# A cross-attention and graph-node kernel: the first probabilities of each score block are turned in their own score bank, the next scores wait for that copy, and the order lists are new

## The chip, the cores and the metric

The kernel runs on one core of one Trainium2 chip. The metric is the device time of one execution in microseconds (us), and the median over several executions is what counts. TensorE (PE) multiplies matrices and transposes, VectorE (DVE) and ScalarE (ACT) work on vectors and read PSUM, GpSimd (POOL) works on vectors in SBUF, and SyncE (SP) issues every DMA of this kernel.

## The reference

The input x has 32 sequences of 128 rows of 256 numbers. First comes a cross-attention with 16 heads of 16, behind a layer norm of x, with its keys and values from a context of the same size, and with a band mask of 64 to each side:

```
x = x + tanh(g_xattn) * (softmax(mask(q k^T / 4)) v @ Wo^T + bo)      q from layernorm(x), k and v from the context
```

Then comes a graph of six nodes behind another layer norm. Node c has 8 heads of 32. Its three inputs are earlier nodes, each taken through an edge matrix:

```
q = ew[c,0] * (nodes[c-1] @ We[eq] + be[eq])          k, v likewise, from nodes up to five steps back
nodes[c] = act_w[c] * (softmax((q Wq)(k Wk)^T / sqrt(32)) (v Wv) @ Wo) + q
x = x + tanh(g_ffn) * (layernorm(nodes[5]) * ln_g + ln_b)
```

## The kernel before, in words

**Tiling.** The 32 sequences are worked on in pairs, 256 tokens at a time. Two pairs are under way together as the two chains z = 0 and z = 1. Eight jobs (ITERS) of two chains make the 32 sequences. In a job each chain passes stage 0, the cross-attention, stages 1 to 6, the nodes, and stage 7, the last output. A step is written `kind part/z stage`, so `T1/02` is the transpose of part 1 of chain 0 in stage 2, `q/10` the cross-attention queries of chain 1.

**Weights.** The projections need an edge matrix times Wq, Wk or Wv. These 18 products (36 halves on TensorE) are made once, in the first job, between the other steps. Each weight is kept as a high float32r part, made by ScalarE, and a rest, made by VectorE; every projection is 8 matmuls with the high part of its input (line 883 or 898) and 4 with the rest of it (line 889 or 903). The finished weights of nodes go to DRAM and are fetched again in later jobs. `PREP_AT` says before which step of each engine each piece is made, `SP_STEPS` when its parts are fetched and stored.

**A score block.** Four heads' scores of four (half, sequence) pairs fill the four PSUM banks `ps_score` (scores, `S`, line 1038; in the cross-attention line 1028 lays the mask first). A node stage has one such block per chain, the cross-attention two. Each bank is one unit, 128 x 512 probabilities:

- `X` (soft): VectorE takes the negated row maximum (line 852), ScalarE makes four exponentials with their row sums (line 703).
- `D` (scale): VectorE inverts the sums (line 857), GpSimd multiplies (line 622).
- `T` (turn_p): TensorE transposes the four tiles into the one bank `ps_turn` (line 1048), VectorE copies them into `probs_t` (line 864).
- `M` (mix): when all units are copied, TensorE multiplies with the values into `ps_out` (line 1065), ScalarE (line 712) and VectorE (line 795, `R`) take the two parts of the result.

With `TURN_BANKS = 1` a unit's transpose waits for the copy of the unit before it, whichever block that is in. The scores of the next block wait for the last exponentials of the block before. Two banks `ps_proj` serve all projections in turn. A `qh`, `v` or `node_out` is taken by ScalarE (lines 657 and 695), a `k` by VectorE (line 847); `turn` (line 979) transposes a normalized input, which `cross_out`, the statistics (line 810), a GpSimd power (line 598) and the normalization (line 828) come ahead of.

**Order.** Nothing is scheduled at run time. `ORDERS` holds one list per engine, and each engine works through it once for every job. Steps in AHEAD belong to the next job, so the cross-attention of chain 0, and the preparing steps of that of chain 1, run beside the last nodes of the job before. An engine waits at its next step until every semaphore of it is there, with everything behind it in its list. SyncE has its own list of fetches and stores. At the start it issues, one after another, the small tables, a context and an input, four cross weights, the mask and the identity, three broadcast rows (`rows`, line 569), the first weight product's parts, and the second chain's context and input; VectorE waits for all seven constants ahead of its first work on them (lines 739 to 744).

```
need(*at("scaled", Step("scale", z, st.stage, st.part, st.job)))
        if u >= TURN_BANKS:
            need(*at("pt_ready", of_unit("turn_p", u - TURN_BANKS)))
        for i in range(G):
            last = nc.tensor.transpose(ps_turn[u % TURN_BANKS][:, i * P:(i + 1) * P], probs[:, u % PROBS, i, :], ident[:])
```

## Time and profile before

| | |
|---|---|
| median of 3 executions | 1651.18 us (1650.13 to 1653.77) |
| the profiled execution | 1653.04 us, span 1651.0 us |
| PE busy | 1490.9 us, 90% of the span |
| DVE, ACT, POOL busy | 1126.9, 1092.9, 665.7 us |
| mean granted TensorE clock | 0.978 |

A span runs from the first to the last instruction. PE busy counts a matmul from its start to its modelled end, and consecutive ones overlap a little, so what TensorE could still save is first of all the time in which it sits idle, and the time in which it runs at a lower granted clock. In a row of the timeline the bracket at its end says how long the engine sat idle ahead of it and what ended that. A value of 1.00 of the granted clock is 2.4 GHz, 0.50 is 1.2 GHz.

### The profile page before, as it was taken

What the parts mean: (1) busy time and instruction counts of PE and PEld (TensorE: products, weight loads), DVE (VectorE), ACT (ScalarE), POOL (GpSimd) and SP (SyncE); (2) the same over time, 40 slices, a digit from 0 to 9 for tenths busy, and PEclk for the clock granted to TensorE, in tenths of its full rate; (3) what the DMA queues carried; (4) which work ended last, traced back from release to release, by engine and by line L of the source; (5) the groups of instructions that cost most, each with busy time, mean ns of one, the idle gap of its engine ahead of it and who ended that gap; (6) DMA issues with size and microseconds to landing.
All of it is one profiled execution on the core that took longest, in us unless ns stands there. A gap on an engine that the chain in (4) does not pass through costs nothing.

```text
span 1651.0 us, 44941 instructions
## 1 busy us (share of the span) xinstructions
PE 1490.9 (90%) x17376; PEld 1347.5 (82%) x17376; DVE 1126.9 (68%) x2598; ACT 1092.9 (66%) x4968; POOL 665.7 (40%) x647
## 2 busy tenths in 40 slices
PE   5899999799988999889997999889998999979996
PEld 4688888689877898789986898768987889868985
DVE  5665667766677676766676666776677766776664
ACT  3666677567765676666776677657776677766774
POOL 2332244434453344533444334443445334353333
PEclk9999999999999999999998999999999999999998
DMA  6423433034311423123321343213341233212310
GB/s 186 166 72 141 140 117 108 22 103 129 120 58 56 128 79 122 52 82 106 116 85 39 97 138 93 85 46 106 102 135 52 59 116 112 82 40 91 108 60 14
DMA packets 54851, 155.49 MB, mean 94 GB/s; under 512 B 6384, under 2 KB 15216, under 8 KB 54640
## 3 DMA queue, kind: packets, MB, share of 16 engines
q1 hardware_dynamic: 54640, 152.63, 29.0%
q8 instruction: 138, 2.26, 0.6%
q14 instruction: 73, 0.60, 0.1%
HBM read 132.68 MB, written 19.92 MB: 92 GB/s over the span
## 4 chain that ended last, share of the span: by engine, by line
PE 73%; DVE 11%; ACT 9%; issue 4%; POOL 2%; DMA 0%; SPq 0%; POOLq 0%; ACTq 0%; DVEq 0%
PE ps_proj L883 21%; PE ps_turn L1048 12%; PE ps_proj L889 10%; PE ps_score L1038 9%; PE ps_out L1065 7%; PE ps_proj L898 6%; ACT probs L703 5%; DVE neg_max L852 3%; PE ps_proj L903 3%; DVE probs_t L864 3%; PE ps_score L1028 2%; PE ps_proj L913 2%; DVE normed_x L828 1%; ACT qh_t L657 1%; ACT node_t L657 1%
## 5 line engine op out<-in xcount | busy, mean ns | idle before, releaser
L622 POOL TENSOR_TENSOR probs<-probs,inv_sum 128x512 f32<-128x512 f32 x512 | 531.9, 1041 | 928.2 <-DVE inv_sum L857 927.8
L703 ACT ACTIVATE probs<-ps_score,neg_max 128x128 f32<-128x128 f32 x2048 | 723.4, 397 | 246.5 <-DVE neg_max L852 244.8
L703 ACT ACTIVATION_READ_ACCUMULATOR probs<-ps_score,neg_max 128x1 f32 x2048 | 487.1, 238 | 0.0
L864 DVE COPY probs_t<-ps_turn 128x512 f32<-128x512 f32 x512 | 349.5, 683 | 177.4 <-PE ps_turn L1048 176.1
L852 DVE TENSOR_REDUCE neg_max<-ps_score 128x4 f32<-128x512 f32 x512 | 337.1, 679 | 97.7 <-PE ps_score L1038 97.1
L1048 PE MATMUL ps_turn<-ident,probs 128*128 128x128 f32 x2048 | 325.1, 282 | 73.1 <-POOL probs L622 36.2
L1048 PEld LDWEIGHTS ps_turn<-ident,probs 128*128 128x128 f32 x2048 | 231.1, 143 | 115.7 <-POOL probs L622 92.3
L883 PE MATMUL ps_proj<-node_t,w_in 128*128 128x256 f32 x1536 | 227.8, 290 | 19.7 <-ACT node_t L657 15.6
L883 PEld LDWEIGHTS ps_proj<-node_t,w_in 128*128 128x128 f32 x1536 | 195.9, 189 | 32.2 <-issue 22.1
L1038 PEld LDWEIGHTS ps_score<-k_t,qh_t 32*128 32x128 f32 x4096 | 133.0, 195 | 39.2 <-issue 39.2
L1038 PE MATMUL ps_score<-k_t,qh_t 32*128 32x128 f32 x4096 | 157.2, 292 | 6.8 <-ACT qh_t L657 6.7
L857 DVE RECIPROCAL inv_sum<-row_sum 128x4 f32<-128x4 f32 x512 | 87.7, 173 | 74.4 <-ACT probs L703 71.2
L657 ACT ACTIVATE qh_t<-ps_proj,b_node 128x256 f32<-128x256 f32 x224 | 97.4, 505 | 53.1 <-PE ps_proj L889 52.4
L712 ACT ACTIVATE o_t<-ps_out,b_node 128x256 fp32r<-128x256 f32 x192 | 83.4, 506 | 68.1 <-PE ps_out L1065 68.1
L889 PE MATMUL ps_proj<-node_t,w_in 128*128 128x256 f32 x768 | 123.6, 283 | 0.0
L883 PE MATMUL ps_proj<-node_t,w_out 128*128 128x256 f32 x768 | 116.9, 295 | 0.0
L883 PE MATMUL ps_proj<-o_t,w_out 128*128 128x256 f32 x768 | 112.6, 288 | 0.0
L898 PE MATMUL ps_proj<-w_in,node_t 128*128 128x256 f32 x768 | 112.3, 288 | 0.0
L883 PEld LDWEIGHTS ps_proj<-node_t,w_out 128*128 128x128 f32 x768 | 98.0, 190 | 14.0 <-issue 13.1
L889 PEld LDWEIGHTS ps_proj<-node_t,w_in 128*128 128x128 f32 x768 | 105.5, 189 | 0.0
L1065 PE MATMUL ps_out<-probs_t,v_row 128*32 128x128 f32 x3072 | 104.6, 277 | 0.8 <-DVE probs_t L864 0.8
L786 DVE SCALAR_TENSOR_TENSOR node_t<-ps_proj,b_node,node_t 128x256 fp32r<-128x256 f32 x160 | 69.8, 478 | 44.6 <-ACT node_t L657 44.6
(110 smaller groups left out, 1868.1 us busy)
## 6 DMA issues: line engine op xcount, KB each, us to landing
w_in<-w_in_dram SPq DMA_DIRECT2D x126, 512.0 KB, 3.8
w_out<-w_out_dram SPq DMA_DIRECT2D x84, 512.0 KB, 4.2
w_in_dram<-w_in SPq DMA_DIRECT2D x18, 512.0 KB, 4.6
w_out_dram<-w_out SPq DMA_DIRECT2D x12, 512.0 KB, 4.7
ctx_t<-ctx_t_dram SPq DMA_DIRECT2D x16, 256.0 KB, 4.4
x_in<-x_dram SPq DMA_DIRECT2D x16, 256.0 KB, 2.9
out_dram<-result SPq DMA_DIRECT2D x16, 256.0 KB, 2.2
probs_t<-we_t_dram SPq DMA_DIRECT2D x13, 256.0 KB, 4.8
```

Source lines behind the costliest of these rows:

```text
L622: nc.gpsimd.tensor_tensor(p, p, bcast(inv_sum[:, u % 4, :], G, SEQ), ALU.mult).then_inc(signal["scaled"], 1)
L657: last = nc.scalar.activation(out[:, h, :], ps[:, h * TOK:(h + 1) * TOK], ACT.Identity, bias=bias[:, h:h + 1])
L703: last = nc.scalar.activation(probs[:, u % PROBS, i, :], ps_score[j][:, i * SEQ:(i + 1) * SEQ], ACT.Exp, bias=neg_max[:, u % 4, i:i + 1], ...
L852: nc.vector.tensor_reduce(neg_max[:, u % 4, :], ps_score[j][:].rearrange("p (i k) -> p i k", i=G), AX_X, ALU.max, negate=True).then_inc(si ...
L857: nc.vector.reciprocal(inv_sum[:, u % 4, :], row_sum[:, u % 4, :]).then_inc(signal["inv_ready"], 1)
L864: nc.vector.tensor_copy(probs_t[z][:, st.part].rearrange("p i q -> p (i q)"), ps_turn[number(st) % TURN_BANKS][:]).then_inc(signal["pt_rea ...
L883: nc.tensor.matmul(ps[:, half * TOK:(half + 1) * TOK], w[:, i, k, half * P:(half + 1) * P], src[:, HIGH, k, :], start=(start and half == 0 ...
L889: last = nc.tensor.matmul(ps[:, half * TOK:(half + 1) * TOK], w[:, HIGH, k, half * P:(half + 1) * P], src[:, REST, k, :], start=False, sto ...
L898: nc.tensor.matmul(ps[:, b * D:(b + 1) * D], src[:, HIGH, k, b * SEQ:(b + 1) * SEQ], w[:, i, k, :], start=(b == 0 and n == 0), stop=False, ...
L1038: last = nc.tensor.matmul(ps_score[j][:, i * SEQ:(i + 1) * SEQ], qh_t[z][rows_j, half, own_seq], k_t[z][rows_j, e, half, own_seq], start=( ...
L1048: last = nc.tensor.transpose(ps_turn[u % TURN_BANKS][:, i * P:(i + 1) * P], probs[:, u % PROBS, i, :], ident[:])
L1065: last = nc.tensor.matmul(ps_out[32 * j:32 * j + 32, i * SEQ:(i + 1) * SEQ], v, probs_t[z][:, G * e + j, i, :], start=(e == 0), stop=(e == ...
```

## The change

The unit with part 0 (and part 4 in the cross-attention) of each block is transposed into its own bank, `ps_score[0]`, instead of into `ps_turn`. `ps_turn` serves the other three. The scores of the next block wait for the copy of that unit beside the last exponentials. All four engines' lists are new, and the cross-attention starts with part 0 instead of part 4. In the "pe" list `T0` and `T1` mostly stand next to each other; the scores and transposes of the cross-attention, `v/00`, `keys/00`, `turn/00` and `v/16` stand elsewhere. The weight products are made in the order in which TensorE first uses them, at other steps. At the start the three rows are fetched last, have a semaphore of their own, and are scaled with the ninth piece of weight; the constants, a context and an input come ahead of the four cross weights. `split` waits for the last readers of the split context.

```diff
 ORDERS = {
     "pe": """
-        S1/10 cross_out/01 T4/10 turn/01 T5/10 S0/10 T6/10 k/01 T7/10 qh/01 T0/10 T1/10 T2/10 S0/01 T3/10 M/10 T0/01
-        cross_out/11 v/01 T1/01 k/02 T2/01 turn/11 T3/01 qh/11 k/11 M/01 S0/11 edge/02 node_out/02 k/12 T0/11 qh/02
-        T1/11 v/11 T2/11 S0/02 T3/11 v/02 M/11 edge/12 T0/02 node_out/12 T1/02 qh/12 k/04 T2/02 S0/12 T3/02 k/03
...
-        node_out/16 T1/06 qh/16 T2/06 keys/00 T3/06 S0/16 M/06 edge/07 last_out/07 T0/16 turn_back/07 q/00 T1/16
-        S1/00 T2/16 keys/10 T3/16 v/00 M/16 T4/00 turn/10 edge/17 T5/00 S0/00 T6/00 v/10 T7/00 last_out/17 T0/00
-        T1/00 T2/00 turn_back/17 T3/00 q/10 M/00
+        S0/10 cross_out/01 T0/10 T1/10 S1/10 turn/01 T2/10 k/01 T3/10 qh/01 T4/10 T5/10 T6/10 T7/10 S0/01 M/10
+        cross_out/11 v/01 T0/01 k/02 T1/01 turn/11 T2/01 k/11 T3/01 qh/11 M/01 S0/11 v/11 edge/02 node_out/02 k/03
+        T0/11 T1/11 qh/02 k/12 T2/11 S0/02 T3/11 v/02 M/11 edge/12 T0/02 node_out/12 T1/02 k/04 qh/12 v/00 T2/02
+        S0/12 T3/02 v/12 M/02 edge/03 node_out/03 T0/12 T1/12 qh/03 v/13 T2/12 S0/03 T3/12 k/13 M/12 edge/13
...
+        node_out/16 T1/06 qh/16 T2/06 turn/00 S0/16 T3/06 keys/00 M/06 edge/07 last_out/07 T0/16 T1/16 turn_back/07
+        q/00 T2/16 S0/00 v/16 keys/10 T3/16 T0/00 turn/10 T1/00 M/16 S1/00 T2/00 edge/17 v/10 T3/00 T4/00
+        last_out/17 T5/00 T6/00 turn_back/17 T7/00 q/10 M/00
     """,
     "dve": """
...
+        X0/10 split/00 X1/10 X2/10 cross_out/01 D0/10 X3/10 D1/10 moments/01 D2/10 T0/10 T1/10 D3/10 normalize/01
+        X4/10 X5/10 turn/01 T2/10 D4/10 X6/10 T3/10 D5/10 X7/10 k/01 D6/10 T4/10 T5/10 D7/10 T6/10 T7/10 X0/01 X1/01
...
+        X0/12 T3/02 X1/12 X2/12 D0/12 R/02 D1/12 D2/12 X3/12 node_out/03 T0/12 T1/12 D3/12 T2/12 X0/03 T3/12 X1/03
@@
-for c in range(NODES):
-    ITEMS += [(c, WQH, WIRES[c]["eq"]), (c, WK, WIRES[c]["ek"]), (c, WV, WIRES[c]["ev"]), (c, WQ, None), (c, WO, None)]
+ITEMS += [(c, w, WIRES[c][EDGE_OF[w]] if w in EDGE_OF else None) for c, w in in_order_of_use()]
+ITEM_OF = {(c, w): n for n, (c, w, _) in enumerate(ITEMS)}
@@ PREP_AT
     "pe": """
-        0 0 3 8 13 16 16 18 18 18 19 19 45 45 46 46 62 64 64 64 64 64 77 77 87 87 88 88 99 99 111 111 112 112 112
-        114
+        1 1 4 4 4 4 4 4 5 5 15 15 46 46 57 57 68 68 69 69 76 76 79 79 87 87 110 110 110 110 121 121 121 121 124 124
     """,
@@
+IN_PLACE = 1
+TURNED = [st._replace(kind="turn_p") for st in UNITS if st.part % G >= IN_PLACE]
...
+ROWS_WITH = 8
...
+        def turn_bank(st):
+
+            return ps_turn[TURNED.index(st) % TURN_BANKS] if st in TURNED else ps_score[st.part % G]
@@ SyncE, the start
             load_ctx(0, 0)
-            stage(0)
             load_x(0, 0)
-            stage(1)
-            stage(2)
             sp.dma_start(ident[:], a["ident"]).then_inc(consts_in, 16)
...
+            for n in range(4):
+                stage(n)
+            stage(4)
+            load_ctx(0, 1)
+            load_x(0, 1)
             for i, name in enumerate(("bo", "ln_g", "ln_b")):
-                sp.dma_start(rows[:, i, :], on_all(a[name], D)).then_inc(consts_in, 16)
-            for n in range(3, FIRST_STAGED):
-                stage(n)
-            for z in range(1, CHAINS):
-                load_ctx(0, z)
-                load_x(0, z)
+                sp.dma_start(rows[:, i, :], on_all(a[name], D)).then_inc(rows_in, 16)
@@ VectorE
-            dve.wait_ge(consts_in, 7 * 16)
+            dve.wait_ge(consts_in, 4 * 16)
...
+                if i == ROWS_WITH:
+                    need(rows_in, 3 * 16)
...
                 if st.kind == "split":
                     dve.wait_ge(ctx_loaded[z], 16 * (st.job + 1))
+                    for kind in ("keys", "v"):
+                        if st.job:
+                            need(*at("projected", Step(kind, z, CROSS, 0, st.job - 1)))
@@ TensorE, scores
                     if had:
                         need(*at("exp_done", had._replace(kind="soft", part=G * had.part + G - 1)))
+                        need(*at("pt_ready", had._replace(kind="turn_p", part=G * had.part + IN_PLACE - 1)))
@@ TensorE, turn_p
-                    u = number(st)
+                    u, bank = number(st), turn_bank(st)
                     need(*at("scaled", Step("scale", z, st.stage, st.part, st.job)))
-                    if u >= TURN_BANKS:
-                        need(*at("pt_ready", of_unit("turn_p", u - TURN_BANKS)))
+                    if st in TURNED and TURNED.index(st) >= TURN_BANKS:
+                        need(*at("pt_ready", TURNED[TURNED.index(st) - TURN_BANKS]))
                     for i in range(G):
-                        last = nc.tensor.transpose(ps_turn[u % TURN_BANKS][:, i * P:(i + 1) * P], probs[:, u % PROBS, i, :], ident[:])
+                        last = nc.tensor.transpose(bank[:, i * P:(i + 1) * P], probs[:, u % PROBS, i, :], ident[:])
```

## Rows read from the trace of the kernel before

**Rows 1.** The page: busy time of each engine, share of the span

```profile
PE 1490.9 (90%) x17376; PEld 1347.5 (82%) x17376; DVE 1126.9 (68%) x2598; ACT 1092.9 (66%) x4968; POOL 665.7 (40%) x647
```

**Rows 2.** Waits of TensorE: waiting line, releaser, us in total, times, longest

```profile
PE ps_turn L1048 <- POOL probs L622: 36.2, 42, 2.6
PE ps_turn L1048 <- DVE probs_t L864: 35.2, 49, 0.9
...
PE ps_proj L883 <- ACT node_t L657: 15.6, 31, 0.6
```

**Rows 3.** Windows of one job: length, busy time by engine, PEclk, DMA, GB/s

```profile
683.00:722.00 39.00, 31.19 (x360) 26.54 (x364) 28.48 (x65) 22.10 (x108) 16.89 (x17) 0.91 0.11 32
722.00:842.00 120.00, 115.98 (x1379) 107.99 (x1376) 80.96 (x184) 87.31 (x392) 49.02 (x47) 1.00 0.37 117
842.00:877.00 35.00, 31.22 (x403) 27.52 (x406) 26.84 (x67) 23.25 (x113) 16.56 (x17) 1.00 0.21 68
...
692.00:696.00 4.00, 4.00 (x31) 3.16 (x33) 1.37 (x3) 0.60 (x1) 2.08 (x2) 0.50 0.00 0
...
698.00:706.00 8.00, 6.20 (x73) 5.33 (x72) 5.93 (x14) 6.26 (x34) 4.16 (x4) 1.00 0.00 0
```

**Rows 4.** Timeline of TensorE, cross-attention of chain 1: start, length, idle before

```profile
685.13 1.21 PE L898 MATMUL ps_proj<-w_cross,o_t 128*128 128x256 f32 x8
...
689.01 0.66 PE L1048 MATMUL ps_turn<-ident,probs 128*128 128x128 f32 x4 [2.20 <-POOL probs L622]
691.35 1.12 PE L979 MATMUL ps_proj<-ident,normed_x 128*128 128x128 f32 x4 [1.69 <-DVE normed_x L828]
...
692.97 2.06 PE L1028 MATMUL ps_score<-band_r,ident_r 128*128 128x512 f32 x4
...
702.53 0.63 PE L1048 MATMUL ps_turn<-ident,probs 128*128 128x128 f32 x4 [0.88 <-DVE probs_t L864]
...
707.18 1.96 PE L1065 MATMUL ps_out<-probs_t,v_pad 128*32 128x128 f32 x64 [0.82 <-DVE probs_t L864]
...
721.76 1.17 PE L1038 MATMUL ps_score<-k_t,qh_t 32*128 32x128 f32 x32
...
898.39 1.02 PE L1048 MATMUL ps_turn<-ident,probs 128*128 128x128 f32 x4 [0.88 <-DVE probs_t L864]
```

**Rows 5.** Timeline of TensorE, the stretch ahead of that: chain 0

```profile
648.35 1.17 PE L1038 MATMUL ps_score<-k_t,qh_t 32*128 32x128 f32 x32
...
681.01 1.96 PE L1065 MATMUL ps_out<-probs_t,v_pad 128*32 128x128 f32 x64
```

**Rows 6.** The page, groups of instructions: busy, mean ns, idle before

```profile
L622 POOL TENSOR_TENSOR probs<-probs,inv_sum 128x512 f32<-128x512 f32 x512 | 531.9, 1041 | 928.2 <-DVE inv_sum L857 927.8
...
L864 DVE COPY probs_t<-ps_turn 128x512 f32<-128x512 f32 x512 | 349.5, 683 | 177.4 <-PE ps_turn L1048 176.1
L852 DVE TENSOR_REDUCE neg_max<-ps_score 128x4 f32<-128x512 f32 x512 | 337.1, 679 | 97.7 <-PE ps_score L1038 97.1
```

**Rows 7.** Timeline of ScalarE: first exponentials of two units, one after another

```profile
685.99 0.37 ACT L703 ACTIVATE probs<-ps_score,neg_max 128x128 f32<-128x128 f32 x1 [2.12 <-DVE neg_max L852]
...
687.38 0.38 ACT L703 ACTIVATE probs<-ps_score,neg_max 128x128 f32<-128x128 f32 x1
```

**Rows 8.** Windows of the start; the columns are those of rows 3

```profile
6.00:8.00 2.00, 0.00 (x0) 0.00 (x0) 0.40 (x8) 0.72 (x1) 0.00 (x0) 1.00 1.06 389
...
10.00:12.00 2.00, 0.00 (x0) 0.00 (x0) 0.00 (x0) 0.00 (x0) 0.00 (x0) 1.00 1.01 118
```

**Rows 9.** Timeline of the start: first constants, first matmul, first scores of chain 1

```profile
14.47 0.23 DVE L740 CAST ident_r<-ident 128x128 fp32r<-128x128 f32 x1 [8.07 <-DMA rows<-ln_b_dram]
...
16.45 2.07 PE L913 MATMUL ps_proj<-probs_t 128*128 128x256 f32 x4 [16.45 <-DMA probs_t<-wq_dram]
...
63.17 1.28 PE L1028 MATMUL ps_score<-band_r,ident_r 128*128 128x512 f32 x4
```

**Rows 10.** Timeline of TensorE at the end: the last mix

```profile
1634.66 1.94 PE L1065 MATMUL ps_out<-probs_t,v_row 128*32 128x128 f32 x32 [0.78 <-DVE probs_t L864]
```

More of the change, by code:

```diff
@@ L97 @@
+        node_out/16 T1/06 D3/06 T2/06 turn/00 X0/16 T3/06 X1/16 keys/00 D0/16 D1/16 X2/16 R/06 X3/16 normalize/10
+        D2/16 T0/16 T1/16 moments/07 D3/16 T2/16 normalize/07 X0/00 X1/00 X2/00 X3/00 D0/00 T3/16 D1/00 keys/10
+        D2/00 T0/00 turn/10 T1/00 R/16 X4/00 D3/00 T2/00 X5/00 D4/00 X6/00 X7/00 D5/00 T3/00 T4/00 D6/00 T5/00 D7/00
+        T6/00 T7/00 moments/17 normalize/17 R/00
     """,
     "act": """
-        X4/10 X5/10 X6/10 X7/10 turn/01 X0/10 X1/10 X2/10 X3/10 qh/01 X0/01 X1/01 M/10 X2/01 X3/01 v/01 turn/11
@@ L115 @@
+        normalize/10
     """,
@@ L139, in whole, with weight_of, in_order_of_use @@
     return steps
+def weight_of(st):
+    if st.stage == CROSS or st.kind == "prep":
+        return None
+    if st.kind in ("qh", "k", "v"):
+        return st.stage - 1, ("qh", "k", "v").index(st.kind)
+    if st.kind in ("edge", "node_out", "last_out"):
+        return st.stage - 2, WQ if st.kind == "edge" else WO
+    return None
+def in_order_of_use():
+    uses = []
+    for st in whole(ORDER["pe"]):
+        if weight_of(st) and weight_of(st) not in uses:
+            uses.append(weight_of(st))
+    return sorted(uses, key=lambda use: use[0] >= 2)
+EDGE_OF = {WQH: "eq", WK: "ek", WV: "ev"}
 ITEMS = [(None, w, None) for w in range(4)]
-for c in range(NODES):
-    ITEMS += [(c, WQH, WIRES[c]["eq"]), (c, WK, WIRES[c]["ek"]), (c, WV, WIRES[c]["ev"]), (c, WQ, None), (c, WO, None)]
+ITEMS += [(c, w, WIRES[c][EDGE_OF[w]] if w in EDGE_OF else None) for c, w in in_order_of_use()]
+ITEM_OF = {(c, w): n for n, (c, w, _) in enumerate(ITEMS)}
 PARTS = [(n, h) for n, item in enumerate(ITEMS) for h in (range(KT) if item[2] is not None else (None,))]
```

92 lines of the change are left out of this document (40 added, 52 removed).

## The prediction, made before the change was run

> **What bounds the kernel now.** I read the page first. It shows TensorE busy for 1490.9 us of a span of 1651.0 us, and no other engine over 68% [rows 1]. So the time is TensorE's, and only two things can give something back without fewer matmuls: its 160 us of idle time, and the time at the lower clock. Next I read the list of what TensorE waits for. Of its idle time 71.4 us stand before the transposes of probabilities, half of it (35.2 us, 49 times, never over 0.9 us) for VectorE's copy out of the one turn bank, the other half for GpSimd's scaling; 15.6 us go to a node that ScalarE has not taken yet [rows 2].
>
> The windows of one job then show where. A job takes 194 us. In its node stages TensorE idles only 4.0 us of 120. In the 35 us ahead, where the last node runs beside the cross-attention of chain 0, it idles 3.8 us, and in the 39 us where the cross-attention of chain 1 must finish before anything else can go on, 7.8 us. In that last stretch the granted clock also falls: it is 0.50 from 692 to 696 us, the lower level, 1.2 GHz [rows 3]. What TensorE did before it fell is in the timeline: behind cross_out it sat idle for 2.20 us, did one transpose, and sat idle for another 1.69 us [rows 4]. A mean of 0.91 over 39 us means some 7 us at this level. The windows of the other jobs look the same.
>
> **The change, part by part.** The matmuls, exponentials, copies and transposes stay the same in kind and number: 512 units with 512 copies, 349.5 us of VectorE [rows 6]. A quarter of the transposes, 128 units, go to another bank. Everything below is idle time that comes or goes. I work against the profiled execution, 1653.0 us; it is 1.9 us above the median of the runs, and I take that off at the end.
>
> *The bank of its own.* Two units in a row were turned 1.51 us apart: 0.63 us of transposing and 0.88 us idle, in which the copy of 0.68 us ran [rows 4, 6]. With T0 in its own bank, T1 behind it waits for no copy. But a unit is made no faster than ScalarE's 1.39 us [rows 7], GpSimd's 1.04 us, or VectorE's maximum and copy of 0.68 us each [rows 6]. So where transposes stand in a chain, one wait of 0.88 us per pair turns into one of up to 0.8 us on the unit itself. As an upper bound the whole 35.2 us goes, as a lower one nothing; I take little from this alone and work out what the new order makes of it.
>
> *The cross-attention of chain 1.* Before, from the end of the first scores (685.2 us; cross_out starts at 685.13) to S0/11 it takes 36.6 us [rows 4]. I laid the new list out by hand with durations of the rows, from the same point, without a slower clock. The first unit is ready 3.8 us behind its scores, as before (689.01 less 685.2). VectorE's list puts the copy of cross_out ahead of D0, so T0 goes at 4.6, T1 at 5.7 us. S1/10 has to wait for the fourth unit's exponentials (0.8 us for the first maximum, four times 1.39 us: 6.3) and for the new copy of T0, done at 6.1; it goes at 6.4 us, and the added wait is hidden under the exponentials. Turn/01 follows at 8.6. ScalarE takes it, then makes four units until 15.2; inverse, GpSimd and the copies of T4 to T6 bring T7 to 17.2, S0/01 to 17.5, and M/10, behind T7's copy, to 18.7 us. Cross_out/11 now stands right behind M/10 and waits for ScalarE to take the result, until 21.7. T0/01 comes at 24.8, M/01 at 32.1 and S0/11 at 33.1 us, each behind the projections listed ahead of it. The clock has to be added. In the stretch of before, from turn/01 at 691.35 to about 697 us, 5.7 us of matmuls took twice their time, a loss of 2.8 us [rows 3, 4]. The new list has about the same pause behind cross_out (3.1 us, then 0.7 and 0.3), so I charge 2.7 us again, now on S1/10. That gives 35.8 against 36.6 us: a gain of 0.8 us in each of 8 jobs, 6.4 us.
>
> *The clock, by row and by rule.* The Trainium skill, "TensorE: Matmul & The Clock Gate", section "HAM oscillation — how this bites in real kernels", says that pauses between bursts send the array back to half rate, and counts half of the throttled time as lost. By that the 7 us would cost 3.5 us a job; the rows say 2.8, because TensorE idles for a part of it. Both hold before and after alike, and the sum stays as it is.
>
> *The cross-attention of chain 0.* From S0/16 to M/00 it is 32.7 us before [rows 5]. The new list puts T3/06, keys/00 and v/16 into this stretch and takes v/00 out of it, net 1.9 us more of work (0.4 a transpose, 1.5 a projection). By hand it takes 33.7 us, with pauses of 0.4 to 1.1 us at T0, T1, T6 and T7. Against 34.6 that is a gain of 0.9 us in 7 jobs, 6.3 us.
>
> *The node stages.* T0 and T1 now mostly go together behind four projections instead of singly. The first fits with ease: 5.9 us of work stand between the scores and T0, which is ready after 3.8. T1 is ready after 3.8 + 1.4 = 5.2 us, later where ScalarE or VectorE does other work between. The scores wait for T0's copy, but T0, T1, a projection of 1.5 us or two and T2 stand between, over the 0.7 us of the copy, so that wait costs nothing; if the cover were gone, it would be 1.5 us, and the k, the edge and the node_out behind the scores would be late with it. Of the 4.0 us idle per job I take one back, for the waits on a taken node that other work now covers: 8 us. The bounds are 4 us gained and, at 0.4 us in each of 12 blocks, 5 us lost per job.
>
> *The start.* SyncE's order changes what VectorE waits for. From 6 to 8 us the DMA engines moved 389 GB/s, from 10 to 12 us, with the three broadcast rows under way, 118 GB/s at the same full share [rows 8]. VectorE started on the constants only at 14.47, behind the last row, and TensorE only at 16.45 us [rows 9]. With the rows last, the constants should land at about 8 and the first weight product's parts at about 12 us: some 5 us sooner. TensorE then also has v/00 to do, and makes 8 halves of products ahead of the first scores instead of 3; later it has fewer of them to fill its pauses with. By hand the first scores of chain 1 start at about 55 us, where they were at 63.17 [rows 9]. I take 7 us of these 8. The rows are then needed at the ninth piece of weight, by when they have landed; if they were late, VectorE's whole list would stand behind them. The split's added wait is for projections that are long done, and costs nothing, since ctx_t is fetched a job ahead. The bounds are 10 us gained and 2 lost.
>
> *The end.* In the last job there is no next cross-attention to fill the pauses of the last four units, which end in M/16 at 1634.66 us [rows 10]. v/16 now stands in one of these pauses: 1 us gained.
>
> *The sum* is 6.4 + 6.3 + 8 + 7 + 1 = 28.7 us; 1653.0 - 28.7 = 1624.3 us, and less the 1.9 us to the median about 1623 us.
>
> **The rivals.** A measurement of this kernel can tell about 0.2%, 3.3 us, from no change.
>
> 1. *The softmax chain sets the pace.* The waits for copies come back as waits for GpSimd and ScalarE, and in the steady jobs nothing is gained. For it: already 36.2 us of the waits before transposes are for GpSimd [rows 2]. Against it: the node stages idle little, and the chains are not full there. Only start and end are left, 8 us: 1643 us.
> 2. *A second stretch at the lower clock.* T4 to T7 of chain 1 now stand in one row with 1.5 us from one to the next, and S0/01 and M/10 right behind. After such a thin stretch the clock could fall once more, and some 5.5 us of matmuls would take twice their time, 2.75 us in each of 8 jobs, 22 us: 1645 us. The page on the clock gate named above speaks for it. So does one job of before: behind such a row, at 898.39 us, a transpose takes 1.02 us where 0.63 is usual [rows 4]. Against it: in the job shown T0 to T2 were as thin, and the clock stayed at 1.00 [rows 3].
> 3. *The pause no longer lowers the clock.* T0 and T1 cut the pause behind cross_out, and the stretch at 0.50 goes away: 2.7 us in 8 jobs, 1601 us. Against it: one transpose stood in that pause before, and did not help.
> 4. *The pair waits (slower than before).* In the node stages T1 stands right behind T0, and its inverse in VectorE's list behind the maxima of other units, moments or R; every step behind T1 on TensorE waits with it. If T1 waits 0.4 us in each of 12 blocks of 8 jobs, that is 38 us: 1661 us. It decides from 0.29 us per block. For it: by hand D1/12 comes behind R/02, and T1/12 just misses. Against it: in other blocks there is over 0.5 us of air.
>
> **How the numbers follow.** My forecast has a chance of 0.46, the softmax chain 0.16, the second slow stretch 0.13, no slow stretch 0.12, and the pair's waits 0.13. The predicted time is the likeliest case's, 1623 us. The range goes from 1603 to 1650 us: below it is a part of the third rival, above it the fourth. The first three rivals and the forecast are faster by over 0.2% but for the edges of two, which with a weak form of the fourth make 0.08 of no change; slower has 0.12, faster 0.80.
>
> **What would show it.** Right: the waits of the transposes for the copy fall from 35.2 to under 20 us, in a steady job S0/11 comes 35 to 36 us behind the first scores' end of chain 1, one stretch per job at 0.50, the first constants' cast before 9 us, and scores without waits on the copy. Wrong: a wait of scores for probs_t in many blocks, T1's waits for GpSimd over 30 us in the node stages, the clock at 0.50 twice in a job, or a first product later than 14 us.

## The result: 0.8% faster, less than half of the forecast gain

| | before | after |
|---|---|---|
| median (lowest to highest) | 1650.66 us (1649.40 to 1653.77) | 1639.14 us (1638.00 to 1641.41, 4 runs) |
| ratio, 95% interval | | 0.9919 (0.9906 to 0.9931) |
| profiled execution, span | 1653.0, 1651.0 us | 1641.4, 1639.5 us |
| mean granted clock | | 0.979 |

The change takes off 11.5 us by the medians (and by the spans of the two profiled executions), 13 by the ratio. The forecast was 1623 us, 28 us less than the 1651 us shown before.

The page of the kernel after, busy time of each engine:

```profile
PE 1504.6 (92%) x17376; PEld 1349.8 (82%) x17376; DVE 1120.5 (68%) x2598; ACT 1100.7 (67%) x4968; POOL 667.6 (41%) x647
```

Against [rows 1] the same 17376 matmul instructions are now busy for 1504.6 us instead of 1490.9. TensorE's idle time fell by 25.2 us (160.1 to 134.9), but 13.7 us of that came back as busy time. A part of the idle time of before was thus no time to be won.

What TensorE waits for after the change (waiting line, releaser, us, times, longest):

```profile
PE ps_score L1075 <- POOL probs L642: 30.6, 24, 2.7
PE ps_turn L1075 <- DVE probs_t L890: 29.0, 41, 0.9
...
PE ps_proj L924 <- ACT o_t L732: 9.5, 8, 1.2
PE ps_turn L1075 <- POOL probs L642: 7.5, 16, 0.8
PE ps_proj L1005 <- DVE normed_x L854: 5.5, 8, 0.7
...
PE ps_proj L909 <- ACT node_t L677: 4.0, 12, 0.4
...
PE ps_score L1055 <- DVE probs_t L890: 1.2, 1, 1.2
```

Against [rows 2]: the waits of transposes went from 71.4 to 67.1 us (29.0 + 30.6 + 7.5). The copy took 35.2 us of them and takes 29.0. GpSimd took 36.2 and takes 38.1. The waits for a taken node fell from 15.6 to 4.0 us. The largest fall is elsewhere, in the waits of `turn` for the normalized input: they were 18.8 us (one line of the waits of before) and are 5.5.

```profile
PE ps_proj L979 <- DVE normed_x L828: 18.8, 16, 1.8
```

Almost all of that was turn/01, which waited 1.69 us in a job behind T4/10 and now, behind S1/10, doesn't. Against it stands a new wait of 9.5 us, of cross_out/11 behind M/10 for the result that ScalarE takes. Of the new wait of the scores for T0's copy there is one case in the whole run, 1.2 us.

Windows of the same job as in [rows 3], in its columns: the cross-attention of chain 1, the node stages, the stretch behind cross_out, and a stretch of the job before:

```profile
683.00:719.00 36.00, 28.68 (x330) 24.34 (x332) 26.34 (x61) 21.48 (x107) 15.10 (x15) 0.91 0.14 39
719.00:838.00 119.00, 116.60 (x1380) 107.32 (x1376) 79.55 (x183) 87.52 (x392) 49.00 (x47) 1.00 0.37 115
688.00:692.00 4.00, 3.66 (x33) 2.69 (x36) 2.12 (x4) 0.41 (x3) 2.02 (x2) 0.50 0.02 5
...
505.00:510.00 5.00, 4.10 (x52) 3.35 (x56) 1.85 (x4) 0.71 (x2) 1.04 (x1) 0.66 0.01 3
```

The stretch at 0.50, the level of 1.2 GHz, is still there once a job. In two of the eight jobs there is a second one, behind T6 and T7; the last row shows one of them. Before, one job had a second one (898.39 us in [rows 4]).

Timeline of TensorE, cross-attention of chain 1, after; compare [rows 4]:

```profile
686.15 0.65 PE L1075 MATMUL ps_score<-ident,probs 128*128 128x128 f32 x4 [2.68 <-POOL probs L642]
687.15 0.97 PE L1075 MATMUL ps_turn<-ident,probs 128*128 128x128 f32 x4 [0.35 <-POOL probs L642]
688.46 2.08 PE L1055 MATMUL ps_score<-band_r,ident_r 128*128 128x512 f32 x4 [0.34 <-ACT probs L723]
...
701.52 0.63 PE L1075 MATMUL ps_turn<-ident,probs 128*128 128x128 f32 x4 [0.88 <-DVE probs_t L890]
...
703.18 1.95 PE L1092 MATMUL ps_out<-probs_t,v_pad 128*32 128x128 f32 x64
706.33 1.21 PE L924 MATMUL ps_proj<-w_cross,o_t 128*128 128x256 f32 x8 [1.20 <-ACT o_t L732]
...
712.43 0.63 PE L1005 MATMUL ps_proj<-ident,normed_x 128*128 128x128 f32 x4 [0.70 <-DVE normed_x L854]
...
718.35 1.17 PE L1065 MATMUL ps_score<-k_t,qh_t 32*128 32x128 f32 x32
```

T0 sits in `ps_score`, T1 follows it by 1.0 us in the turn bank, and S1/10 waits for the fourth unit's exponentials and not for the copy. That order is the one of the hand layout. The low clock has moved: T1 takes 0.97 us, S1/10 4.1 us instead of 2.3, turn/01 1.11 us. From the end of chain 1's first scores (681.8) to S0/11 are 36.5 us; before they were 36.6.

Where the 11.5 us came from, read off the starts of M/10 (TensorE, `ps_out<-probs_t,v_pad`, the later of the two in each job), in the profiled executions:

| stretch | before | after | gained |
|---|---|---|---|
| start to M/10 of the first job | 87.0 | 86.0 | 1.0 |
| to M/10 of the second job | 231.4 | 228.4 | 3.0 |
| to M/10 of the last job, six jobs | 1167.1 | 1163.7 | 3.4 |
| to the end of the span | 165.5 | 161.4 | 4.1 |

So most came from the first job and the end, and a steady job gives 0.6 us where the forecast had 2.7. Of the 3.0 us in the second row 2.0 come in the first job, between M/10 and S0/11.

### The profile page after: what moved, and what is told of

It is laid out like the page before. It is cut to its first block, busy times and chain, and to the rows that moved or that the text cites. A ratio compares the mean times of both kernels' runs of the same rounds, so it can differ in the third digit from the quotient of the medians.

```text
span 1639.5 us, 44802 instructions
## 1 busy us (share of the span) xinstructions
PE 1504.6 (92%) x17376; PEld 1349.8 (82%) x17376; DVE 1120.5 (68%) x2598; ACT 1100.7 (67%) x4968; POOL 667.6 (41%) x647
## 4 chain that ended last, share of the span: by engine, by line
PE 74%; ACT 11%; DVE 10%; issue 3%; POOL 2%; SPq 0%; DMA 0%; POOLq 0%; ACTq 0%; DVEq 0%
PE ps_proj L909 24%; PE ps_proj L915 11%; PE ps_score L1065 9%; PE ps_turn L1075 9%; PE ps_proj L924 6%; ACT probs L723 6%; PE ps_out L1092 6%; DVE probs_t L890 4%; PE ps_proj L929 3%; PE ps_score L1055 3%; DVE neg_max L878 2%; ACT node_t L677 2%; PE ps_score L1075 1%; PE ps_proj L939 1%; POOL probs L642 1%
## 5 line engine op out<-in xcount | busy, mean ns | idle before, releaser
L642 POOL TENSOR_TENSOR probs<-probs,inv_sum 128x512 f32<-128x512 f32 x512 | 532.4, 1044 | 891.3 <-DVE inv_sum L883 890.4
L723 ACT ACTIVATION_READ_ACCUMULATOR probs<-ps_score,neg_max 128x1 f32 x2048 | 472.8, 231 | 0.0
L890 DVE COPY probs_t<-ps_turn 128x512 f32<-128x512 f32 x384 | 262.4, 683 | 131.8 <-PE ps_turn L1075 130.8
L1075 PE MATMUL ps_turn<-ident,probs 128*128 128x128 f32 x1536 | 244.7, 283 | 37.5 <-DVE probs_t L890 29.0
L1075 PEld LDWEIGHTS ps_turn<-ident,probs 128*128 128x128 f32 x1536 | 173.8, 143 | 68.0 <-POOL probs L642 47.1
L909 PEld LDWEIGHTS ps_proj<-node_t,w_in 128*128 128x128 f32 x1536 | 195.4, 189 | 32.0 <-issue 12.9
L909 PE MATMUL ps_proj<-node_t,w_out 128*128 128x256 f32 x768 | 116.0, 293 | 0.0
L821 DVE SCALAR_TENSOR_TENSOR o_t<-ps_out,b_node,o_t 128x256 fp32r<-128x256 f32 x192 | 83.9, 478 | 42.5 <-ACT o_t L732 42.3
L924 PE MATMUL ps_proj<-w_in,node_t 128*128 128x256 f32 x768 | 111.2, 287 | 0.1
L1075 PE MATMUL ps_score<-ident,probs 128*128 128x128 f32 x512 | 78.5, 276 | 30.6 <-POOL probs L642 30.6
```

What stands on the lines that cost most here:

```text
L642: nc.gpsimd.tensor_tensor(p, p, bcast(inv_sum[:, u % 4, :], G, SEQ), ALU.mult).then_inc(signal["scaled"], 1)
L723: last = nc.scalar.activation(probs[:, u % PROBS, i, :], ps_score[j][:, i * SEQ:(i + 1) * SEQ], ACT.Exp, bias=neg_max[:, u % 4, i:i + 1], ...
L890: nc.vector.tensor_copy(probs_t[z][:, st.part].rearrange("p i q -> p (i q)"), turn_bank(st)[:]).then_inc(signal["pt_ready"], 1)
L909: nc.tensor.matmul(ps[:, half * TOK:(half + 1) * TOK], w[:, i, k, half * P:(half + 1) * P], src[:, HIGH, k, :], start=(start and half == 0 ...
L924: nc.tensor.matmul(ps[:, b * D:(b + 1) * D], src[:, HIGH, k, b * SEQ:(b + 1) * SEQ], w[:, i, k, :], start=(b == 0 and n == 0), stop=False, ...
L1075: last = nc.tensor.transpose(bank[:, i * P:(i + 1) * P], probs[:, u % PROBS, i, :], ident[:])
```

## The experiments

Ten kernels ran, one of them twice. Ratios are to the kernel before on the same chip, with 95% intervals. The kernel before had medians from 1650.66 to 1654.03 us beside them, so a kernel is compared with the change through the ratios: 0.01 is 16.5 us, and the change itself stands at 0.9919.

### The new orders on one bank

```diff
-IN_PLACE = 1
+IN_PLACE = 0
@@ scores
-                        need(*at("pt_ready", had._replace(kind="turn_p", part=G * had.part + IN_PLACE - 1)))
```

> The changed kernel with all its new orders, but with every unit turned in the one turn bank again, and without the scores' wait for the copy. Theory A (units come no faster than 1.4 to 1.5 us, so the bank of its own is worth little): T1 right behind T0 now waits 0.9 us for the copy in most blocks, and of that only a part was hidden before; up to 16 blocks of 8 jobs at some 0.3 us of lost time, 1645 to 1680 us. Theory B (the bank was worth much, and the new orders lost it again elsewhere, so that old orders plus bank would win): over 1690 us here, and under 1630 us for the old orders with the bank.

1871.95 us (1864.07 to 1878.13), ratio 1.132 (1.129 to 1.135). Theory A is out. Theory B's first half, over 1690 us here, holds; its second half fails in the next kernel, and neither had the size. The copies' waits (waits of TensorE), T1's wait (its timeline) and the copy's place (timeline of VectorE, one block earlier, where T1 waits 2.16 us):

```profile
PE ps_turn L1074 <- DVE probs_t L890: 233.1, 151, 2.8
```

```profile
635.36 0.63 PE L1074 MATMUL ps_turn<-ident,probs 128*128 128x128 f32 x4 [2.77 <-DVE probs_t L890]
```

```profile
619.35 0.88 DVE L812 SCALAR_TENSOR_TENSOR node_t<-ps_proj,b_node,node_t 128x256 fp32r<-128x256 f32 x2
620.14 0.68 DVE L890 COPY probs_t<-ps_turn 128x512 f32<-128x512 f32 x1
```

In the new list T1 stands right behind T0, so on one bank it needs T0's copy. That copy stands behind node_out in VectorE's list, and T1 waits up to 2.8 us instead of 0.9. What a bank is worth thus depends on how late the copy behind it comes. The copies' waits cost 204 us more than after (233.1 less 29.0).

### The bank alone, in the old orders

```diff
+IN_PLACE = 1
+TURNED = [st._replace(kind="turn_p") for st in UNITS if st.part % G >= IN_PLACE]
@@ scores
+                        need(*at("pt_ready", had._replace(kind="turn_p", part=G * had.part + IN_PLACE - 1)))
@@ turn_p
-                    if u >= TURN_BANKS:
-                        need(*at("pt_ready", of_unit("turn_p", u - TURN_BANKS)))
+                    if st in TURNED and TURNED.index(st) >= TURN_BANKS:
+                        need(*at("pt_ready", TURNED[TURNED.index(st) - TURN_BANKS]))
```

> The kernel before, with its own orders, start and weight order, and only the first unit of each block turned in its score bank, with the scores' wait. Theory A: the waits of transposes for a copy fall by a third or less of their 35 us, and part of that comes back as waits for GpSimd: 1643 to 1650 us. Theory B: most of the 35 us goes: below 1630 us. A rise would mean that the scores now wait for the copy in the old order.

1645.47 us (1644.32 to 1646.33), ratio 0.9955 (0.9939 to 0.9970). Its waits of TensorE:

```profile
PE ps_score L1055 <- POOL probs L628: 31.8, 33, 2.6
PE ps_turn L1055 <- POOL probs L628: 22.2, 35, 1.2
...
PE ps_turn L1055 <- DVE probs_t L870: 9.1, 16, 0.9
```

The copies' waits fall from 35.2 to 9.1 us, and the waits for GpSimd rise from 36.2 to 54.0. As the prediction had it, a wait on the copy turns mostly into one on the unit itself. Still the bank alone brings 7.4 us, over half of what the whole change does. The rest comes with the new orders, start and end. Theory A had the time; the copies' waits fell by three quarters, where it had a third.

Where the bank's gain comes from, and what the new order makes of it, can be read off the same profiles. From the end of chain 1's first scores to S0/11 the seven later jobs took 257.1 us together before and 251.4 us with the bank alone: 0.8 us a job, the size that the prediction had for this stretch. With the new orders they take 258.0 us, 3.2 us of it by the two second stretches at the lower clock (one profiled execution each). In the node stages the bank alone changes nothing (120.9 us from S0/11 to S0/16, as before). So in the cross-attention of chain 1 the bank pays, and the new order gives it back.

### Two banks of their own

```diff
-IN_PLACE = 1
+IN_PLACE = 2
```

> The changed kernel with the second unit of each block in its own score bank too; the next scores wait for that copy. Theory A (units arrive no faster than 1.4 to 1.5 us; copies that are still waited for stand between T5, T6 and T7 and between T0 and T1 of the cross-attention): one such wait of 0.9 us less per cross-attention, the waits for copies from 29 to some 20 us, and the time between 1635 and 1640 us. Theory B (the one bank still costs TensorE its 29 us): 1620 to 1630 us. Slower than 1641 would mean that the scores wait for the second copy.

1657.92 us (1644.03 to 1664.82), ratio 1.0026 (1.0004 to 1.0047): neither theory, but the case that the scores wait for the second copy. One row of its waits of TensorE:

```profile
PE ps_score L1055 <- DVE probs_t L890: 23.0, 16, 2.8
```

Only one transpose waits for a copy any more (0.9 us), but the first matmul of the scores in the cross-attention does, 16 times, 23.0 us: S1 cannot start before T1's copy, and behind S1 stands the rest of the list. From S0/16 to M/00, where S1/00 now waits 1.90 us, a job takes 37.0 instead of 34.0 us, and behind that wait the clock falls once in each of the seven later jobs (0.83 on average from 470 to 480 us). The added wait, 1.2 us in all for one unit, for two costs 18 us against the change, more than the change had won.

### One column scaled on GpSimd

Here GpSimd multiplies only the first of each head's 128 columns by the inverse sum; the division of the others is left out.

```diff
-                    nc.gpsimd.tensor_tensor(p, p, bcast(inv_sum[:, u % 4, :], G, SEQ),
+                    nc.gpsimd.tensor_tensor(p[:, :, 0:1], p[:, :, 0:1], bcast(inv_sum[:, u % 4, :], G, 1),
```

> The changed kernel with GpSimd's scaling cut to one column of 128 in each tile: it leaves out the division by the row sum for the other columns. A unit then reaches TensorE some 0.8 us sooner, and ScalarE's and VectorE's work is the same. Theory G (the node stages are bound by TensorE's own issue, so that a shorter chain behind the scores changes nothing there): from scores to scores in the node stages within 0.1 us of the changed kernel's 11.8 and 11.9 us, a gain of 0.8 to 2 us per job in the cross-attention alone, 1623 to 1634 us. Theory H (the node stages wait for units in ways that the list of waits does not show): 11.0 to 11.5 us from scores to scores in the nodes, below 1615 us.

1628.27 us (1625.78 to 1631.32), ratio 0.9841 (0.9821 to 0.9862). The instruction fell from 1044 to 204 ns, and 12.9 us are won. From S0/11 to S0/16 a job takes 119.0 us, as after the change; from S0/16 to the next S0/11 it takes 74.1 instead of 74.9 us. Theory G holds. GpSimd's scaling is on the path only in the cross-attention and at the ends; in the node stages a unit that comes sooner wins nothing. A part of the wait only moves: the scores of the cross-attention now wait 16.0 us for the last exponentials, where they waited 3.5.

```profile
PE ps_score L1055 <- ACT probs L723: 16.0, 14, 1.7
```

### The pause behind cross_out filled

Nine matmuls whose result nobody reads go in front of the first transpose of chain 1's cross-attention, into the output bank that the next mix overwrites.

```diff
+FILL = {0: 9}
...
+            def fill(mix, n):
+                had = before(mix, MIXES)
+                if had:
+                    need(*at("out_taken", had._replace(kind="out_rest")))
+                for _ in range(n):
+                    nc.tensor.matmul(ps_out[:], ident_r[:], band_r[:].rearrange("p h k -> p (h k)"), start=True, stop=True)
...
+                if st.kind == "turn_p" and (z, st.stage) == (1, CROSS) and st.part in FILL:
+                    fill(Step("mix", z, CROSS, 0, st.job), FILL[st.part])
```

> The changed kernel with nine more matmuls (128x512, float32r, into the output bank, which the next mix overwrites; nothing reads them) in each pause of 2.7 us behind cross_out of chain 0. Theory C (that pause lowers the clock, and the clock costs 2 to 2.8 us in a job): no stretch at 0.50 behind it, and 1617 to 1625 us. Theory D (the clock falls from something else, or its loss is hidden): the stretch stays, and 1637 to 1645 us.

1624.23 us (1622.93 to 1625.98), ratio 0.9825 (0.9811 to 0.9839), 15.5 us faster than the change alone. Timeline of TensorE in the same job, and a window (columns of [rows 3]):

```profile
672.55 2.23 PE L1000 MATMUL ps_out<-band_r,ident_r 128*128 128x512 f32 x9
675.40 0.66 PE L1085 MATMUL ps_score<-ident,probs 128*128 128x128 f32 x4 [0.62 <-POOL probs L643]
...
677.71 1.20 PE L1065 MATMUL ps_score<-band_r,ident_r 128*128 128x512 f32 x4 [0.66 <-ACT probs L724]
678.84 1.17 PE L1075 MATMUL ps_score<-k_t,qh_t 32*128 32x128 f32 x32
...
690.16 1.96 PE L1102 MATMUL ps_out<-probs_t,v_pad 128*32 128x128 f32 x64
```

```profile
668.00:690.00 22.00, 18.17 (x217) 14.60 (x209) 18.06 (x40) 13.64 (x69) 13.20 (x13) 1.00 0.08 25
```

The 2.68 us of idle time are 0.62 now, the clock stays at 1.00, S1/10 takes 2.3 us and not 4.1. From cross_out/01 (671.03) to M/10 are 19.1 us; after the change alone they are 21.4 (681.79 to 703.18). Theory C holds by its time. Yet three of the seven later jobs still have a short fall of the clock, two of them behind the waits of T6 and T7 (M/10 takes 3.05 us in one), and need 35.6 to 35.8 us to S0/11 instead of 34.3.

### More filling: warm-up, and the pauses ahead of T6 and T7

```diff
-FILL = {0: 9}
+FILL = {0: 9, 6: 3, 7: 3}
...
+            need(prep_dve, 1)
+            for _ in range(9):
+                nc.tensor.matmul(ps_out[:], ident_r[:], band_r[:].rearrange("p h k -> p (h k)"), start=True, stop=True)
```

> The kernel of the filled pause (ratio to before 0.9825) with two more fills: nine such matmuls ahead of the first step, once the constants are there, and three each ahead of T6 and T7 of chain 1, whose pauses are 0.9 us. Theory C (each fall of the clock costs what was at half rate behind it): the first ten us of matmuls run at full rate, 3 to 5 us less, and no second stretch in any job, 1 to 3 us less in all: ratio 0.977 to 0.981. Theory D (the start hangs on weight pieces, and fills delay the transposes): ratio 0.982 to 0.985.

> The kernel after with the nine dummy matmuls in each job's pause, and nine more ahead of the first step of TensorE's list at the start, without those ahead of T6 and T7. Theory C: the fill of the pause alone gave 1624; the warm-up lets the first products run at the full clock: M/10 of the first job at some 80 us instead of 86, and 1618 to 1621 us, ratio 0.979 to 0.981. If it is the extra fills ahead of T6 and T7 that took 1624 to 1618, this one stays at 1623 to 1625.

All three: 1617.64 us (1617.06 to 1618.29), ratio 0.9781 (0.9766 to 0.9795). Without those ahead of T6 and T7: 1620.26 us (1618.25 to 1622.63), 0.9803 (0.9787 to 0.9819). Both lie where theory C had them. The two steps are small and the intervals of each overlap the next, so what the warm-up gives by itself is not shown; both together are, 7 us under the filled pause (0.9825 to 0.9781). With the fills ahead of T6 and T7 one of the seven later jobs is left with a fall of the clock; with the pause filled alone, or with it and the warm-up, it is three. In the profiled executions the mean granted clock rose from 0.979 (after) over 0.994 (the pause filled) to 0.997, and M/10 of the first job comes at 79.0 us (80.3 without those ahead of T6 and T7, 81.3 with the pause alone). This is the best version: 2.2% (36 us) under the kernel before, 23 us under the change.

### The same filling in the kernel before

Seven fills ahead of T4/10, which is first there, and five ahead of turn/01:

```diff
+FILL = {4: 7}
...
+                if (st.kind, z, st.stage) == ("turn", 0, 1):
+                    fill(Step("mix", 1, CROSS, 0, st.job), 5)
```

> The kernel before, with its old orders and banks, with dummy float32r matmuls of 128x512 into the output bank in the pauses of the cross-attention of chain 1: seven ahead of T4/10 and five ahead of turn/01. Theory C (the low-clock stretch comes from the idle pause behind cross_out and costs the kernel before the same 2 to 3 us a job, so what the fill gives is separate from the change): 1651 less some 20 us, 1628 to 1638 us, ratio 0.987 to 0.992, no window at a clock of 0.50 in the steady jobs, and S0/16 to the next S0/11 falls from 73.5 to 71 us or so. Theory J (the fill pays only in the new order, where four transposes stand in a row behind it): within 4 us of 1651, the fills delaying the transposes by what the clock gives.

1643.86 us (1638.92 to 1645.39), ratio 0.9945 (0.9927 to 0.9962): between what C and J expected. In three jobs it works and the stretch from S0/16 to S0/11 falls from 73.4 to 71.1 us. In two the clock falls further down instead, behind T1 and T2 of chain 1, in two more ahead of the fill, before M/00 in the cross-attention of chain 0 (72.4 us), and it falls at the end (windows, columns of [rows 3]; timeline):

```profile
478.00:488.00 10.00, 7.92 (x100) 6.70 (x98) 6.00 (x17) 5.13 (x24) 5.36 (x7) 0.83 0.15 54
...
684.00:690.00 6.00, 4.86 (x27) 3.40 (x26) 5.06 (x16) 5.55 (x30) 3.44 (x4) 1.00 0.28 87
890.00:900.00 10.00, 7.96 (x112) 6.25 (x109) 5.63 (x11) 5.34 (x25) 2.73 (x3) 0.66 0.01 2
...
1622.00:1632.00 10.00, 7.91 (x58) 6.66 (x59) 3.10 (x6) 0.84 (x2) 3.86 (x4) 0.51 0.08 26
```

```profile
891.10 0.63 PE L1060 MATMUL ps_turn<-ident,probs 128*128 128x128 f32 x4 [0.87 <-DVE probs_t L865]
891.65 1.96 PE L1050 MATMUL ps_score<-k_t,qh_t 32*128 32x128 f32 x32
...
895.44 3.51 PE L1077 MATMUL ps_out<-probs_t,v_pad 128*32 128x128 f32 x64 [0.78 <-DVE probs_t L865]
```

Behind two transposes with 0.9 us of idle time each, M/10 takes 3.51 instead of 1.96 us. With the fills in both, the change is worth some 20 us (0.9945 to 0.9825); without them it is worth 13 by its ratio. The two kernels were filled differently, and the filled kernel of before still loses to the clock in four jobs, so this is no clean pair: that the clock kept back a part of what the new orders won is suggested by it, not shown.

### v/16 back to its old place

The last job's pauses got v/16 by the change. Here it goes back in front of edge/16, and in ScalarE's list likewise:

```diff
-T3/15 edge/16 M/15 T0/06
+T3/15 v/16 edge/16 M/15 T0/06
...
-        q/00 T2/16 S0/00 v/16 keys/10 T3/16 T0/00 turn/10
+        q/00 T2/16 S0/00 keys/10 T3/16 T0/00 turn/10
```

> The changed kernel with one projection (v of chain 1 in stage 6) back where it stood before, ahead of the last node's scores, instead of beside the cross-attention of chain 0 and, in the last job, in the pauses of the last four units. Theory I (it keeps TensorE busy at the end and the clock up, which is where the end's 4 us come from): the last units at the lower clock again, and the end from the last scores on 1 to 3 us longer, 1640 to 1643 us. Theory J (it fills nothing): within 1 us of 1639 us.

1647.81 us (1645.46 to 1649.44), ratio 0.9961 (0.9948 to 0.9974): this one step in the list is worth 6.9 us, half of what the change gives. Theory I had the cause and the end right, and the time too low by 5 us. With the bank's 7.4 us that is as much as the whole change; a kernel with these two alone was not run, so whether they add up is open. TensorE at the end, first with v/16 back, then after the change (its v/16 is the two rows of L924 and L929):

```profile
1624.98 0.66 PE L1075 MATMUL ps_turn<-ident,probs 128*128 128x128 f32 x4 [2.22 <-POOL probs L642]
1626.42 1.94 PE L1092 MATMUL ps_out<-probs_t,v_row 128*32 128x128 f32 x32 [0.79 <-DVE probs_t L890]
1628.28 2.08 PE L909 MATMUL ps_proj<-node_t,w_out 128*128 128x256 f32 x8
```

```profile
1621.25 1.18 PE L924 MATMUL ps_proj<-w_in,node_t 128*128 128x256 f32 x8
1622.27 0.63 PE L929 MATMUL ps_proj<-w_in,node_t 128*128 128x256 f32 x4
1623.71 0.66 PE L1075 MATMUL ps_turn<-ident,probs 128*128 128x128 f32 x4 [0.81 <-POOL probs L642]
1625.25 1.08 PE L1092 MATMUL ps_out<-probs_t,v_row 128*32 128x128 f32 x32 [0.88 <-DVE probs_t L890]
1626.26 1.22 PE L909 MATMUL ps_proj<-node_t,w_out 128*128 128x256 f32 x8
```

With v/16 in the pause TensorE waits 0.81 and not 2.22 us, the clock stays up, and the last mix and the output projections take 1.08 and 1.22 us instead of 1.94 and 2.08. From the last scores to the end are 28.0 us instead of 30.6, the 30.7 of before. In each of the other jobs S0/11 to S0/11 grows by 0.5 us (1.0 more in the node stages, 0.5 less in the cross-attention); with the 2.6 us of the end that makes 6.1 of the 6.9 us.

### The rows fetched early

The three broadcast rows are fetched ahead of the fourth piece of weight instead of last. It ran twice.

```diff
-            for n in range(4):
+            for n in range(3):
                 stage(n)
-            stage(4)
-            load_ctx(0, 1)
-            load_x(0, 1)
             for i, name in enumerate(("bo", "ln_g", "ln_b")):
                 sp.dma_start(rows[:, i, :], on_all(a[name], D)).then_inc(rows_in, 16)
+            for n in range(3, 5):
+                stage(n)
+            load_ctx(0, 1)
+            load_x(0, 1)
```

> The changed kernel with the three broadcast rows fetched ahead of the fourth cross weight again, as in the kernel before. VectorE still waits for four constants alone. Theory E (my prediction's start: the broadcast rows held the first product back by some 4 us, and that comes through): the first product 3 to 5 us later and the whole 3 to 5 us slower, 1642 to 1644 us. Theory F (the start is held by the chain of weight pieces through two banks and three engines, and the new kernel wins nothing there): the first product later, but the first mixes within 1 us, and 1638 to 1640 us.

> The kernel after, with the three broadcast rows fetched ahead of the fourth piece of weight instead of last, a second time, to see whether the start or its variation differs. Theory F (the place of the rows is worth some 5 us at the start, as one profiled execution had it: M/00 at 64.8 us): 1644 us in the median. Theory H (the start of this kernel is set by TensorE's products and moments, not by where the rows stand): 1638 to 1641 us, M/00 of the first job near 61 us in the profiled execution.

1639.98 us (1637.73 to 1649.12) and 1640.14 us (1638.28 to 1643.43), ratios 0.9930 (0.9909 to 0.9951) and 0.9930 (0.9915 to 0.9945). By the ratios they are 1.8 us above the change, less than the intervals can tell. Theory E is out: the first matmul comes at 12.3 and 12.2 us, not later than after (12.79), and the first product waits for its parts until 16.55 and 16.27 us, 1.0 and 0.8 us later than after (15.52). Yet M/00 of the first job stood at 64.8 and 63.2 us in the two profiles, against 60.6 after. The filled kernel shows what else moves it: up to M/00 its instructions are those of the change, and it has M/00 at 56.9. Windows of the filled kernel and of the change, columns of [rows 3]:

```profile
50.00:60.00 10.00, 8.79 (x112) 7.54 (x112) 5.15 (x11) 6.30 (x21) 3.59 (x4) 1.00 0.36 143
```

```profile
50.00:60.00 10.00, 7.42 (x40) 6.47 (x41) 5.55 (x13) 6.65 (x29) 5.25 (x5) 0.83 0.03 13
```

Of the 3.7 us between these two, 2.0 are there at 22 us already (the keys' projection starts at 19.88 and at 21.93 us; the first matmul 0.7 us earlier, and the matmuls behind it are at full rate from 17.7 and not from 21.9 us), and the rest comes at 50 to 60 us, where the clock falls in one and not in the other. The mean granted clock from 50 to 66 us goes with M/00: 1.00, 0.89, 0.79 and 0.68 where M/00 comes at 56.9, 60.6, 63.2 and 64.8 us. Theory H holds by the median, though not by M/00: no effect of the place of the rows is clear of the noise, where one profile would have said 4 us.

## Why the prediction was wrong in size

**What held.** The direction, the low-clock stretch behind cross_out in every job, the bank alone turning copy waits into unit waits, the added wait that costs next to nothing (1.2 us), and the first constants' cast before 9 us (7.82). The hand layout was good to 0.4 us at T0, T1 and S1/10 and to 0.1 us at M/10: with the 2.7 us for the clock it gave cross_out/11 at 24.4 us behind the scores' end, and the trace has 24.5 (706.33 less 681.8). Of the other signs, the waits for the copy did not fall under 20 us (29.0), S0/11 came at 36.5 and not at 35 to 36 us, the clock fell twice in two jobs, and the first product came later than 14 us (15.52).

**The step that failed** is the sum of the steady jobs: 20.7 us in three terms, 2.7 per job, where 0.6 came.

- *The node stages, 8 us forecast.* From S0/11 to S0/16 a job took 120.85 us and takes 118.85, but 1.9 us of work left this stretch. Counting that work at its full length, the gain is 0.1 us a job and not 1.0. (It need not count in full: v/16, 1.5 us of work, cost this stretch 1.0 us when it was put back.) I took the 4.0 us idle in 120 as time that other work could cover. After the change 2.4 us of 119 are idle and busy time has not fallen by the work moved (116.60 us against 116.0 in [rows 3]'s 120). The idle time was swapped for slower issue of the same matmuls. From start to start, less the idle time ahead of the next, the scores and the first eight matmuls of each projection take what they took; it is the transposes that take longer, 39 of them 19.4 us where 40 took 18.3. The bank alone in the old orders has 18.1 us for 40, so it comes with the new order, in which a transpose often stands right behind another. That GpSimd does not bound these stages is shown by the one-column kernel, whose distances there are the same; for ScalarE and VectorE no run shows it.
- *The cross-attention of chain 1, 6.4 us forecast.* 36.5 us, where the hand layout said 35.8 and before had 36.6. The missing 0.7 us is one wait that I passed over: turn/11 waits 0.70 us for the normalized input, at 712.43 (before it waited 0.68 us). On top the clock falls a second time in two of the jobs (the 0.66 window above): there T7 takes 1.08 us instead of 0.63 and S0/01 2.09 instead of 1.17, and the stretch is about 1.6 us longer in each. So over the seven later jobs this term is negative, 258.0 against 257.1 us; only the first job gains, 2.2 us. This is my second rival in a small form: it named the right place and condition, and came in 2 jobs of 8, against one before.
- *The cross-attention of chain 0, 6.3 us forecast.* 33.95 us from S0/16 to M/00, forecast 33.7. With 1.9 us of work moved in, some 0.6 us a job is gained and not 0.9. The mechanism was right.
- *The start, 7 us forecast, 1.0 came in the profiles.* The rows of the new start, VectorE and TensorE, answer to [rows 9]:

```profile
7.82 0.23 DVE L760 CAST ident_r<-ident 128x128 fp32r<-128x128 f32 x1 [1.41 <-DMA b_cross<-b_cross_dram]
```

```profile
12.79 2.08 PE L924 MATMUL ps_proj<-w_cross,ctx_s 128*128 128x256 f32 x8 [12.79 <-DVE w_cross L773]
...
15.52 1.91 PE L939 MATMUL ps_proj<-probs_t 128*128 128x256 f32 x4
...
45.02 1.15 PE L1055 MATMUL ps_score<-band_r,ident_r 128*128 128x512 f32 x4 [1.18 <-DVE probs_t L890]
...
52.36 1.06 PE L1075 MATMUL ps_turn<-ident,probs 128*128 128x128 f32 x4 [0.75 <-DVE probs_t L890]
...
62.49 1.19 PE L1055 MATMUL ps_score<-band_r,ident_r 128*128 128x512 f32 x4
```

  The constants came 6.7 us sooner and the first matmul 3.7 us, at 12.79. But that matmul is v/00's, and the first product behind it starts at 15.52, only 0.9 us sooner than before (16.45) and not 5. Chain 1's first scores come at 62.49, not 55. TensorE has done as many halves of products by then as before (12), and lost the 3 us in between: 1.3 us more waits, and some 1.8 us of low clock from 52 to 56 us. The prediction names no charge for the clock in this term, and none for the waits of the softmax chain (1.18 us for T0's copy at 45.02 among them, the one case of the new wait).
- *The end, 1 us forecast.* 28.0 us instead of 30.7, with 1.9 us more of work in it. The mechanism (v/16 in a pause) was right, its size not: it also keeps the clock up. The putting back shows this.

**Rivals.** The third, that the low-clock stretch goes away, did not come by the change but by the fills, which shows what it was worth: 15.5 us. The fourth did not come: no T1 of a node stage waits at all; the 7.5 us for GpSimd in the turn bank are those of the cross-attentions and of the last units. The first is true in part: the transposes' waits fell by only 4 us and are for GpSimd in their larger part, and a GpSimd operation four fifths shorter gave 12.9 us. That and the fill's 15.5 us are of one size; which is the greater the intervals don't say.

*The clock, by row and by rule.* By the rows, T0 behind the 2.68 us pause still ran at the usual 0.65 us, and the matmuls from T1 at 687.15 (0.97 us) to turn/01 at 692.49 (1.11 us) at half the clock. The Trainium skill, "TensorE: Matmul & The Clock Gate", section "HAM oscillation — how this bites in real kernels", says that pauses between bursts send the array back to half rate. The runs agree: the clock fell behind the pauses of 2.68 and 2.22 us and, in a few jobs, behind two of 0.87 us; in most jobs it did not fall behind two such short ones. The price came out lower than the prediction's 2.7 us: removing the stretch took 2.3 us a job off (191.3 instead of 193.6 us).

**What stays open.** Why the clock falls behind the two short waits in two jobs and not in the others, and why it falls at 52 us in some executions. Why the transposes take longer to issue in the new order. Whether the bank and v/16 alone would give the whole gain. What the new start is worth by itself: only the place of the three rows was put back.

## What to carry to other kernels

Idle time in a stage that TensorE filled to 97% was no reserve here: count what a stage takes from its first scores to its last, with the work that moves in or out, and not the idle share. Where TensorE must pause for over 2 us, look whether the next matmuls run at half the clock, and put work in: useful work from a neighbouring stage if there is some (v/16: 6.9 us), dummy matmuls into a bank that is free if not (15.5 us). Before granting a tile a bank of its own, look at what stands ahead of its copy in the copying engine's list: it was worth 7 us in the old order and 230 in the new one, and a second one cost 18.

## What the hardware showed that I had not expected

- Nine extra matmuls of 128x512 a job, 2.23 us of TensorE's time, make the kernel 15.5 us faster, with no other change.
- One projection of 1.5 us, moved from a full stage into a pause, is worth 6.9 us, 2.6 of them at the end.
- Two executions with the same instructions up to 57 us differ by 3.7 us there: 2.0 us by when the first matmul starts and when the matmuls behind it reach full rate, the rest by whether the clock falls at 50 to 60 us.
